# The indices of the first eight x gathers come from a transfer of their own

**Profiler page.** The page is one execution under the profiler, slowest core; times in us unless marked ns, Lnnn a source line. Parts: engine busy times, 40 slices in busy tenths (PEclk is TensorE's granted clock), DMA queues, the critical chain, the costliest instruction groups (busy, mean ns, idle before and its releaser), DMA issues.

```text
span 1844.5 us, 30145 instructions
## 1 busy us (share of the span) xinstructions
PE 1615.8 (88%) x8940; PEld 1217.5 (66%) x8940; DVE 1103.8 (60%) x2961; ACT 1164.4 (63%) x2049; POOL 1351.7 (73%) x1378
## 2 busy tenths in 40 slices
PE   7947899998999988589999898898689989899874
PEld 4524665655666665368878776676378878878773
DVE  7988667898987775120147666674020056677752
ACT  3579234765779987388855444453488878877730
POOL 5777577777777777577777777777477777777775
PEclk9969555998999999789999989999889999999985
DMA  8512233544455555696643434434696643333333
GB/s 271 202 46 68 68 99 76 168 140 139 130 153 166 156 176 171 195 290 191 195 124 112 117 99 122 121 117 140 200 296 195 198 117 85 106 96 105 117 112 108
DMA packets 197306, 266.70 MB, mean 145 GB/s; under 512 B 38588, under 2 KB 150336, under 8 KB 197140
## 3 DMA queue, kind: packets, MB, share of 16 engines
q1 hardware_dynamic: 149492, 173.27, 28.8%
q0 software_dynamic: 43840, 89.72, 18.8%
q10 hardware_dynamic: 3808, 1.71, 0.4%
HBM read 183.04 MB, written 81.52 MB: 143 GB/s over the span
## 4 chain that ended last, share of the span: by engine, by line
POOL 38%; PE 25%; issue 14%; DVE 14%; ACT 5%; DMA 2%; DVEq 1%; SPq 0%; POOLq 0%; ACTq 0%
POOL ring L1032 38%; PE psD L1336 4%; DVE V L2002 3%; PE psRB L1259 3%; PE psGR L1259 3%; PE psB L1336 2%; PE psB L1307 2%; PE psT L1389 2%; DVE S L1944 2%; PE psB L1404 1%; PE psB L1308 1%; DVE rows L1758 1%; ACT oT L1534 1%; PE psD L1404 1%; ACT oT L1537 1%
## 5 line engine op out<-in xcount | busy, mean ns | idle before, releaser
L1032 POOL DMA_INDIRECT ring<-ytab,idxc x1274 | 1240.7, 974 | 434.2 <-issue 383.7
L1336 PE MATMUL psD<-afull,xs 128*128 128x488 f32 (+1 forms) x1078 | 337.5, 440 | 34.6 <-ACT afull L1557 16.7
L2083 DVE TENSOR_SCALAR okb<-odd_h,reck 128x429 fp32r<-128x429 f16 (+2 forms) x450 | 286.9, 685 | 113.8 <-PE psD L1404 91.7
L1557 ACT ACTIVATE afull<-aring 128x976 fp32r<-128x976 uint8 (+3 forms) x250 | 233.0, 990 | 50.2 <-PE psD L1336 23.6
L1336 PEld LDWEIGHTS psD<-afull,xs 128*128 128x128 f32 (+1 forms) x1078 | 210.0, 200 | 74.6 <-DVE xs L2121 18.5
L1259 PE MATMUL psGR<-S,ring 128*128 128x68 f32 (+2 forms) x1288 | 187.2, 295 | 41.7 <-DMA ring<-ytab,idxc 35.8
L1259 PEld LDWEIGHTS psGR<-S,ring 128*128 128x128 f32 x1288 | 182.6, 213 | 54.8 <-issue 46.9
L1259 PE MATMUL psRB<-S,ring 128*128 128x68 f32 (+2 forms) x1260 | 180.8, 293 | 28.6 <-DMA ring<-ytab,idxc 27.4
L1259 PEld LDWEIGHTS psRB<-S,ring 128*128 128x128 f32 x1260 | 177.4, 212 | 39.8 <-issue 31.0
L1525 ACT ACTIVATE V<-V,val 128x25 f16<-128x25 f16 (+3 forms) x384 | 116.6, 442 | 116.8 <-DVE V L1978 116.5
L1404 PE MATMUL psD<-okb,gs 128*128 128x428 f32 (+2 forms) x700 | 182.8, 383 | 2.6 <-DVE okb L2083 1.2
(11 more groups left out here) (258 smaller groups left out, 2597.3 us busy)
## 6 DMA issues: line engine op xcount, KB each, us to landing
ytab<-yst SPq DMA_DIRECT2D x144, 256.0 KB
aring<-a_dram SPq DMA_DIRECT2D x96, 244.0 KB
ring<-ytab,idxc POOLq DMA_INDIRECT x1274
S<-s_dram SPq DMA_DIRECT2D x88, 138.0 KB
a_dram<-aring SPq DMA_DIRECT2D x48, 244.0 KB
aring<-a_dram SPq DMA_DIRECT2D x24, 488.0 KB
S<-s_dram SPq DMA_DIRECT2D x66, 174.0 KB
hrows<-yst SPq DMA_DIRECT2D x96, 64.0 KB
```

Source lines behind the costliest of these rows:

```text
L1032: e.indirect_dma_start(rows_at(n, i, m), None, Y[li % 2], bass.IndirectOffsetOnAxis(ap=idxc[0:m, t:t + 1], axis=0)).then_inc(landed(n), 16)
L1336: last = e.matmul(bank[:, 0:KD], xs[0:m, s, i, :], a, start=(i == 0 and s == 0), stop=(i == NB - 1 and s == 1))
L1557: e.activation(afull[:, n % AF, 0:m, :], counts(it[1], cc % AS)[:, o:o + m, :], ACT.Copy).then_inc(q["s_cv"], 1)
L2083: last = e.tensor_scalar(run3(okb[:, n % 3 * 2 + j, 0:NR * c + 1]), keys_of[c], reck[:, at:at + 1], None, ALU.is_equal)
```

**Starting point.**

- median of 3 runs: 1847.28 us
- profiled execution, its own time: 1846.3 us
- its span: 1844.5 us
- busy: PE / POOL / ACT / DVE: 88% / 73% / 63% / 60%
- chain that ended last: POOL / PE / issue / DVE: 38% / 25% / 14% / 14%
- `ring` gathers (L1032) in that chain: 38%

**Reference program.**

```python
for l in range(3):
    x_src = h[src]                                  # gather of rows
    out = h @ root[l] + bias[l]
    for r in range(4):                              # relation of the edge
        mask = (edge_type == r)
        s = segment_sum(x_src * mask[:, None], dst, 6250)
        c = segment_sum(mask, dst, 6250)
        out = out + (s / maximum(c, 1.0)[:, None]) @ W[l, r]
    h = relu(out) if l < 2 else out
return layernorm(x + h)
```

**Patch.** A tile `xsoon` (128 x 8) is added. The first thing that SyncE issues is a transfer that fills it from `src`, with edge 128 j + p of the straight tiles going to partition p, column j: 1024 pieces of four bytes. GpSimd waits for this transfer instead of for `xidx`, takes the indices of gathers 0 to 7 from `xsoon`, and waits for `xidx` before gather 8.

```diff
+SOON = 8
...
+        xsoon = sb("xsoon", [P, SOON], I32)
...
         def sync_engine(e):
+            t = XT[0] * P
+            e.dma_start(xsoon[:], src[t:t + SOON * P].rearrange("(j p) -> p j", p=P)).then_inc(q["s_xf"], 16)
             load_rows(e, a_dst, dst, q["s_e1"])
             load_rows(e, a_src, src, q["s_e0"])
             load_rows(e, a_typ, typ, q["s_e0"])
...
             e.wait_ge(q["s_fill"], 1)
-            e.wait_ge(q["s_xi"], 1)
+            e.wait_ge(q["s_xf"], 16)
             for j in range(NXT):
+                if j == SOON:
+                    e.wait_ge(q["s_xi"], 1)
                 if ring_of.get(j, headed) < headed:
                     e.wait_ge(q["s_prod"], 1)
-                e.indirect_dma_start(x_row(j), None, x, bass.IndirectOffsetOnAxis(ap=xidx[:, j:j + 1], axis=0)
+                rows = xsoon[:, j:j + 1] if j < SOON else xidx[:, j:j + 1]
+                e.indirect_dma_start(x_row(j), None, x, bass.IndirectOffsetOnAxis(ap=rows, axis=0)
                                      ).then_inc(s_xr[j // 4], 16)
```

More of the change, by code:

```diff
@@ L707, in rgcn_kernel @@
                  "s_mask s_copy s_rep s_bd s_oh s_dn s_fd s_fp s_wd s_mb s_xa s_cv tSP tPE tACT tDVE tPOOL gd gp s_xw s_n1 "
-                 "s_bt s_ot s_oa s_oz s_bg s_gv s_ok s_bdn s_xi s_xk s_xz s_xo s_xpe s_xe s_xg").split()
+                 "s_bt s_ot s_oa s_oz s_bg s_gv s_ok s_bdn s_xi s_xf s_xk s_xz s_xo s_xpe s_xe s_xg").split()
         q = {n: sem(n) for n in names}
```

**Outcome.** The kernel needs nearly the same time, 0.48% more.

With the change the kernel takes 1855.24 us (median of 10 runs, 1849.05 to 1860.71), before 1845.50 us (10 runs, 1844.16 to 1848.51, the three shown above among them). The ratio is 1.0048, 95% interval 1.0033 to 1.0063: about 9 us slower. The profiled execution of after took 1860.71 us, the top of its range, and its span is 1858.8 us; so the start of the trace is a safer reading than the distance at its end.

A forecast was written before the change was run, and what follows sets the result against it. The prediction took the strand from the landing of the edge rows through VectorE to bound the kernel, not the gathers. No gain from early gathers plus 2.7 us of transfer on 1847.3 gave 1850.0 us, range 1844.5 to 1857.0.

The forecast's parts named there:

- a change within 0.2%: Whole kernel: time stays within 0.2% of before; chance 0.53.
- slower by over 0.2%: Whole kernel: time rises by more than 0.2%; chance 0.37.
- the lead is worth nothing: GpSimd: eight gathers move some 10 us ahead, but the gather at 216.33 still starts when TensorE allows; gain nothing.
- some 23 us of idle time: GpSimd before the gather at 216.33: a lead of 10 us raises its idle time from 13.36 to about 23 us.
- The way to the other side: GpSimd's fifth gather loses its stall, transfer fits idle queues: about 3 us earlier, 1844 us; faster by over 0.2%: 0.10.
- The transfer delays the edge rows by 2.0 to 3.6 us: Queue at the start: 64 elements per engine at 31 to 57 ns each go ahead of dst, src and types.
- The delay of the edge rows is the delay of the kernel: VectorE at the start: it starts as much later as the edge rows land; nothing before the first sums recovers it.
- The sum, 1847.3 + 2.7: Whole kernel: 2.7 us for the transfer's delay added to 1847.3, no gain from the gathers, giving 1850.0 us.

**Why the prediction was half right.**

The time, 1855.24 us, lies inside the predicted range of 1844.5 to 1857.0, near its top, but the forecast was 1850.0, and the outcome held most likely, a change within 0.2%, did not come; slower by over 0.2% had been given 0.37. That the range took the result in is partly luck, for most of the loss came in ways the prediction did not have.

The main cause of the 9 us: the loads at the start land later, and TensorE's order passes that on to VectorE, whose chain the kernel hangs on. The load of x blocks 8 to 19 lands at 25.4 us instead of 18.1, and the first sums start 7.9 us later. Two costs of like size make it late. One is the transfer with its early gathers: with the new tile allocated last, so that no other tile moved, the change cost 0.20% (0.07 to 0.32). The other is where the new tile lies: allocated in the place that the change gives it, with no transfer, no new wait and all gathers as before, it alone cost 0.17% (0.06 to 0.29), and the rows of x, then written 32 bytes past multiples of 512, came in slower packets: 35 instead of 27 ns for the 512 bytes of one row, 116 instead of 89 ns for four rows. That this is what the moved tile costs is read from the packets; every tile behind it moved too. The two add up to 0.37%; the change measured 0.48% (0.33 to 0.63), so the sum agrees within the intervals. Inside the first cost the early gathers weigh most: with the tile in the change's place, the transfer without early gathers had the load of x land at 22.4 us, 0.4 later than the tile alone, and with the early gathers it landed at 25.4. The granted clock adds to the delay: behind its wait of 4.03 us for the load TensorE had 0.50 of full speed, and the step from the transposes to VectorE's copy took 3.61 us instead of 2.17, which is 1.4 of the 8.4 us that the big compare was late.

Point by point:

- The gathers of x come early, but the lead is worth nothing, since GpSimd waits for a ring slot anyway before the first sums are through. This held. The gathers started at 4.2 instead of 18.0 us, yet the gather behind that wait went from 216.33 to 224.26 us, 7.9 us later, by just as much as the first sums; GpSimd idled 15.98 us before it instead of 13.36. Not all of the lead reached this wait, as had been assumed (some 23 us of idle time): 6.05 us went to waiting for the turned indices, 5.77 to the stores of ytab and 7.50 to straight tiles in the ring, and the first gather from ytab started 3.3 us sooner, not some 10. The way to the other side did not open either: the gather of 6.38 us at 23.12, which was to lose its stall, only gave it to another gather (6.61 us at 31.32). In both kernels that gather starts 0.5 to 0.7 us after VectorE's compare, and the stall moved with the compare.
- The transfer delays the edge rows by 2.0 to 3.6 us, and so VectorE's start. The size held, 2.8 us with the change, 2.1 with the tile allocated last, but in part by luck: with the tile in its place and no transfer at all VectorE already started 1.3 us late. Nor did the reasoning hold. It charged each element 31 to 57 ns, the mean of other packets, and the 1024 elements took 9 ns each, 1024 * 9 / 16 = 0.6 us of the engines. Bringing the indices as 128 pieces of 32 bytes cost as much (0.45%). Why a transfer with so little work of its own delays the edge rows stays open; how much of the 2.1 us belongs to its place at the head of the queue and how much to the gathers' traffic was not measured apart with the tile last.
- The delay of the edge rows is the delay of the kernel. This is the step that failed. The sum, 1847.3 + 2.7, followed only the load that ended last before. The load of x had landed just 0.4 us before TensorE came to the transposes that need it (18.1 against 18.49), and when it slips by 7.3 us those start 7.0 us later, the turn queued behind them with them: that wait, and not the edge rows, ends last. With TensorE's third turn moved ahead of the transposes of those x blocks, the change cost 0.20% instead of 0.48%; the same move on the kernel before changed nothing (ratio 0.9996).
- What was not seen at all: the new tile of 32 bytes moves every tile that is allocated behind it. The prediction counted what the change issues and waits for, and nothing of where things then lie.

The Trainium skill, page "DMA: Bandwidth & Descriptors", section "How a descriptor splits into AXI transactions", says that a descriptor that does not start at a multiple of 256 bytes begins with a transaction from the boundary below. By that rule, as an estimate, 512 bytes from offset 32 need three transactions and 17 beats instead of two and 16. The traces agree that the place costs time, but the packet grew by 116 / 89, 1.30, and not by 17 / 16; the count of transactions, 3 / 2, would be too much. The page's text is of reads, and here the place written to had moved.

The end of the trace lies 14.3 us behind that of before, 6 us more than the start explains. That profiled run is the slowest of its ten; medians differ by 9.7 us. What the layers behind add beyond the start, about 1 to 2 us, was not settled: the kernel before with TensorE's third turn moved, equal to before in its median, also reached its third layer 1.6 us later than before in its profiled run.

**What to carry to other kernels.**

A new tile is a change of layout: compare the addresses of all tiles that DMAs write before and after it, and allocate a small newcomer last, or pad it, so that hot destinations keep their alignment. A kernel with one more tile and nothing else is a cheap control for any change that adds one. And when something is put at the head of a busy queue, look at all loads behind and beside it and at what an in-order engine has queued behind each, not only at the load that ended last: what counts is how long before its use each landed.

**What the hardware showed that had not been expected.**

Loads of x into rows that begin 32 bytes past a multiple of 512 ran at 287 to 295 GB/s (from 13 to 19 us, all traffic counted), into rows at the multiple at 370 to 383 GB/s, with the DMA engines busy in both; packets of 2048 bytes (four rows) took 116 to 118 against 88 or 89 ns, those of 512 bytes 32 to 35 against 27. This held in all kernels with the moved rows and in none of the others. Which offsets other than 32 do this, and whether 256 would be enough, was not tried.

Single four-byte elements from DRAM cost 9 ns each on a DMA engine, and a transfer of 1024 of them landed 2.5 us after its issue, one of 128 pieces of 32 bytes 2.2 us after. The kernel's loss was the same with either (0.48% and 0.45%).

TensorE's granted clock fell from 1.00 to 0.50 in a wait of 4.03 us for a load, in one of 2.98 us with the turn moved ahead of those x blocks, and in one of 2.07 us with the tile alone; in one of 2.06 us, with the 32-byte pieces, and in those of 0.9 to 1.0 us it stayed at 1.00. Where it fell, four transposes took 1.11 instead of 0.60 us. So one late load can cost more than its own delay.
